# Layer 1 attention of a Flamingo block: low halves of the weights from VectorE to GpSimd, and four changes of order

## The chip, the cores and the metric

The kernel runs on one core of a Trainium2 chip, as one launch. The metric is the device time in microseconds (us), the median of the runs. The engines are named as in the profile: PE (TensorE, matmuls and transposes; PEld its weight loads), DVE (VectorE), ACT (ScalarE), POOL (GpSimd) and SP (SyncE, which here only issues DMAs). Each engine runs its own program in order and meets the others at semaphores. POOL has a DMA queue of its own, for gathers and scatters by index.

## The reference

Input: x of 16 sequences x 128 tokens x 256, a context of the same shape, two layers of weights. All arithmetic is in float32.

```
x = x + tanh(g_xattn[0]) * conv_mix(layernorm(x), k, bias, ctx)       # layer 0: long convolution per head pair
x = x + tanh(g_ffn[0])   * moe(layernorm(x), 8 experts, top 2, plus one shared expert)
x = x + tanh(g_xattn[1]) * mha(layernorm(x), ctx, ctx)                # layer 1: 16 heads of 16, causal mask
x = x + tanh(g_ffn[1])   * lora_ffn(layernorm(x), 8 adapters of rank 16, top 2)

mha:      scores = q k^T / 4, masked with -10000 above the diagonal; softmax; times v
lora_ffn: h_e = silu(x Wup + 2 x Aup_e Bup_e) * (x Wgate + 2 x Agate_e Bgate_e)
          out = (sum_e c_e h_e) Wdown + sum_e 2 (c_e h_e) Adown_e Bdown_e
```

## The kernel before

The kernel has four stages, one for each line above: A (convolution, until about 160 us), B (experts, with a shared one), C (attention, about 392 to 547) and D (the feed-forward with adapters, to the end). The 16 sequences form 4 groups of 4.

**The two halves of a float32 weight.** PE multiplies in a rounded format. To keep float32 accuracy each weight is held as a high part (what the rounded format holds, written by ACT) and a low part (the weight less its high part). The weights of D come from memory as 8 pieces of 960 columns, alternately into two buffers, stg1[0] and stg1[1]. ACT writes the high part of a piece (`c_high`, line 896, w1H) and DVE its low part in two halves of 480 columns (`split_low1`, line 1578, w1L); the second half counts up the semaphore w1L_ready. All this goes on during stage C: per group of sequences, pieces 2g and 2g+1. Stage D waits for all 8.

**Stage C.** A group has 8 steps k, one for each sequence and half of the heads. Step k on PE: the scores of step k+2 (`c_scores`, line 2128, eight matmuls, and two of line 2132 that add the mask), the transpose of the last result (`c_turn_o`, line 2166), the product with the values (`c_values`, line 2153), the transposes of the next step's exp (`c_turn_p`, line 2142). On DVE: `c_shift` finds the maximum of the scores (line 1542), raises it to the mask's value (line 1546) and subtracts it (line 1552). Every second step `c_finish` divides the result and adds it to X (lines 1560, 1561, 1566); PE's next `c_turn_o` waits for line 1561. Between them DVE takes steps of the layernorm of the next group (`norm.take`, many operations on 4 columns, lines 1080 to 1112), and in k = 2, 3, 6 and 7 a half of a split. ACT: exp (line 901), evacuation of the transposes (line 910) and of the result (line 921), the normalised q (`c_norm_one`, line 763), and in k = 1 and 5 the high part of a piece of weights. In the last group ACT also normalises the first sequences for D (`d_norm_one`, line 932) and PE transposes them in k = 4 to 7 (`d_turn_x0`, line 2179); ACT copies each out ahead of its next exp (line 937).

**SP in stage C.** For each half r of a group it issues the keys of the next group (`keys`, line 521, 16 DMAs), its values (`values`, line 525) and the next piece of weights (`weights1`, line 531), in one queue, with the waits written between them:

```
sp.wait_ge(scores_ready, 8 * g + 4 * r + 4)
keys(g + 1, r)
sp.wait_ge(pv_done, 1 + 8 * g + 4 * r + 4)
values(g + 1, r)
weights1(g + 1, r)          # first waits for w1L_ready >= 2 * (g + 1) + r - 1
```

The scores of step 4 of a group are the first that read the keys of r = 1.

**POOL in stage C.** After the expert blocks it issues 32 gathers (line 670) that add the experts' rows to X, two for each sequence, the second after the landing of the first. The last group's start when stage B is done with it. Then it waits for all low parts and copies two small pieces of them (line 705).

Of the kernel before, what the change touches and what calls it, by code (L numbers as in the profile page):

```python
# [17 lines left out]
F32 = mybir.dt.float32  # L18
# [3 lines left out]
ALU = mybir.AluOpType  # L22
# [7 lines left out]
G = 4  # L30
# [25 lines left out]
W1C = W1N // W1K  # L56
# [86 lines left out]
def flamingo_kernel(nc, x, ctx_nat, ctx_half, ctx_t, ctx_one, filt, bias, gates, w0, wr, w1, gw, ramp_in, out):  # L143
    es = ExitStack()
    with es:
# [280 lines left out]
        def _(sp):  # L426
# [89 lines left out]
            def keys(g, r):  # L516

                src = ctx_t[bass.ds(g, 1)].rearrange("a p (k b) t -> (a p) b k t", k=DT)
                for h in range(HH):
                    for b in range(2):  # L520
                        sp.dma_start(kbd[h * HD:(h + 1) * HD, r, b, :, h % 2, :],
                                     src[h * HD:(h + 1) * HD, 2 * r + b, :, :]).then_inc(kbd_loaded[r], 16)
# [5 lines left out]
            def weights1(g, r):  # L528
                if not isinstance(g, int) or g > 0:
                    sp.wait_ge(w1L_ready, 2 * g + r - 1)  # L530
                sp.dma_start(stg1[r], w1[bass.ds(2 * g + r, 1)].rearrange("a p n -> (a p) n")
                             ).then_inc(stg1_loaded[r], 16)
# [8 lines left out]
            with sp.Fori(0, G - 1) as g:  # L541
                for r in range(2):

                    sp.wait_ge(scores_ready, 8 * g + 4 * r + 4)
                    keys(g + 1, r)
                    sp.wait_ge(pv_done, 1 + 8 * g + 4 * r + 4)
                    values(g + 1, r)
                    weights1(g + 1, r)
            def rows(n):
                sp.wait_ge(rows_ready, n + 1)  # L550
                sp.dma_start(rows_d[n], prow).then_inc(rows_stored, 16)
# [20 lines left out]
        def _(pool):  # L572
# [116 lines left out]
            for g in range(G):  # L689
# [3 lines left out]
                for i in (0, 2):  # L693
                    gather(g * BG + i, 0)
                    gather(g * BG + i + 1, 0)
                    for k in (i, i + 1):
                        pool.wait_ge(gathered[0][k], 16 * (g + 1))
                        gather(g * BG + k, 1)

            pool.wait_ge(w1L_ready, W1K)  # L700
            for w in (w1H, w1L):

# [12 lines left out]
        def _(act):  # L715
# [40 lines left out]
            def c_norm_one(g, b):  # L756

                if g == 0 and b % 2 == 0:
                    act.wait_ge(ln_ready, LN_C + b // 2 + 1)
                elif g and b == 0:  # L760
                    act.wait_ge(ln_ready, LN_C + g + 2)
                t = bass.ds(g * BG + b, 1)
                nc.scalar.activation(qn[:, b:b + 1, :], X[:, t, :], ACT.Identity, bias=cnb[:, t], scale=crs[:, t]
                                     ).then_inc(vN_ready, 1)
# [133 lines left out]
            def c_exp(g, k):  # L898
                n = 8 * g + k
                act.wait_ge(shifted, n + 1)  # L900
                nc.scalar.activation(E_[:, k % 2], E_[:, k % 2], ACT.Exp).then_inc(exp_done, 1)  # L901

            def c_evac(g, k):
                n = 8 * g + k
                act.wait_ge(p_turned, n + 1)
                if isinstance(n, int) and n < 2:
                    pass
                else:
                    act.wait_ge(pv_done, 1 + n - 1)
                nc.scalar.activation(PT_[:, k % 2], PTP[:].rearrange("p (h k) -> p h k", h=HH), ACT.Copy  # L910
                                     ).then_inc(pT_ready, 1)
# [55 lines left out]
            for b in range(2):  # L967
                nc.scalar.activation(qT[:, b], bank[2][:, b * D:(b + 1) * D].rearrange("p (k t) -> p k t", k=DT),
                                     ACT.Copy).then_inc(qT_ready, 1)
            c_exp(0, 0)  # L970
            c_evac(0, 0)
            c_exp(0, 1)
            c_norm_one(0, 2)
            for g in range(G - 1):
                c_steps(g, True)
            c_steps(G - 1, False)
# [92 lines left out]
        def _(dve):  # L1069
# [361 lines left out]
            def c_norm(lo, hi):  # L1431

                return norm_steps(hi - lo, lambda b: X[:, lo + b], cst[:, lo:hi], cmv[:, lo:hi], cvar[:, lo:hi],
                                  ctmp[:, lo:hi], crs[:, lo:hi], cnb[:, lo:hi], HD ** -0.5)

            def rows_complete(g, lo=0, hi=BG):

                for i in range(lo, hi):
                    dve.wait_ge(gathered[1][i], 16 * (g + 1))
# [96 lines left out]
            def c_shift(g, k, beside=Steps()):  # L1536

                n = 8 * g + k
                u = k % 2
                dve.wait_ge(scores_ready, n + 1)  # L1540
                S = S_[u][:].rearrange("p (h k) -> p h k", h=HH)
                step.mark(nc.vector.tensor_reduce(mx[:, u], S, AX_X, ALU.max))  # L1542
                found = step.value()
                beside.take(2)
                dve.wait_ge(dve_step, found)
                step.mark(nc.vector.tensor_scalar(mx[:, u], mx[:, u], MASKED, None, ALU.max))
                found = step.value()
                beside.take(2)
                dve.wait_ge(dve_step, found)
                if not (isinstance(n, int) and n < 2):  # L1550
                    dve.wait_ge(p_turned, n - 1)
                nc.vector.scalar_tensor_tensor(out=E_[:, u], in0=S, scalar=MASKED,  # L1552
                                               in1=mx[:, u].unsqueeze(2).to_broadcast([P, HH, P]),
                                               op0=ALU.max, op1=ALU.subtract).then_inc(shifted, 1)
# [16 lines left out]
                return norm_steps(hi - lo, lambda b: X[:, lo + b], pstat[:, lo:hi], pmv[:, lo:hi], pvar[:, lo:hi],  # L1571
                                  ptmp[:, lo:hi], prs[:, lo:hi], pnb[:, lo:hi], None)

            def split_low1(g, r, half):
                n = 2 * g + r
                dve.wait_ge(w1H_ready, n + 1)
                w = W1C // 2
                part = nc.vector.tensor_tensor(w1L[:, n * W1C + half * w:n * W1C + (half + 1) * w],
                                               stg1[r][:, half * w:(half + 1) * w],
                                               w1H[:, n * W1C + half * w:n * W1C + (half + 1) * w].bitcast(F32),  # L1580
                                               ALU.subtract)
                if half:
                    part.then_inc(w1L_ready, 1)

            def c_steps(g, more):
                norm = Steps()
                if not more:
                    dve.wait_ge(qT_turned, BG * G)
                    dve.wait_ge(c_done, B - BG)
                    norm = d_norm(0, BG)  # L1590
                for k in range(8):
                    if more and k == NORM_AT[g]:
                        rows_complete(g + 1)
                        norm = c_norm(BG * (g + 1), BG * (g + 2))
                    if k and (k < 6 or more):
                        c_shift(g + (k + 2) // 8, (k + 2) % 8, norm)
                    if not more and k == 3:
                        norm.take_all()
                        norm = d_norm(BG, B - BG)
                    norm.take((3, 3, 8, 8)[k % 4] if more and g == 0 else 3 if more else 6)  # L1600
                    if k in (2, 3, 6, 7):
                        split_low1(g, k // 4, k % 2)
                    if more and k == (2 if g == G - 2 else 3):
                        norm.take_all()
                    if k and k % 2 == 0:
                        c_finish(g, k // 2 - 1)
                if more:
                    c_shift(g + 1, 2)
                norm.take_all()
                c_finish(g, BG - 1)  # L1610
# [235 lines left out]

            nc.vector.memset(OT, 0.0).then_inc(ot_zeroed, 1)
            c_shift(0, 0)
            c_shift(0, 1)
            rows_complete(0, 2, 4)  # L1850
            norm = c_norm(2, 4)
            norm.take(4)
            c_shift(0, 2, norm)
            norm.take_all()
            for g in range(G - 1):
                c_steps(g, True)
            c_steps(G - 1, False)
# [21 lines left out]
        def _(pe):  # L1879
# [313 lines left out]
            def c_steps(g, more):  # L2193
                for k in range(8):
                    turned = q_turned_in(g, k)
                    if turned:
                        pe.wait_ge(ot_taken, 8 * g + k)
                        c_turn_q(*turned)
                    if k and (k < 6 or more):
                        c_scores(g + (k + 2) // 8, (k + 2) % 8)  # L2200
                    if not more and k in TURN_AT:
                        pe.wait_ge(ot_taken, 8 * g + k)
                        d_turn_x0(TURN_AT.index(k))
                    if k:
                        c_turn_o(g, k - 1)
                    if turned:
                        pe.wait_ge(qT_ready, BG * turned[0] + turned[1] + 1)
                    if not more and k in TURN_AT:
                        pe.wait_ge(x0T_ready, TURN_AT.index(k) + 1)
                    c_values(g, k)  # L2210
                    if k < 7 or more:
                        c_turn_p(g + (k + 1) // 8, (k + 1) % 8)
                if more:
                    c_scores(g + 1, 2)
                c_turn_o(g, 7)
# [267 lines left out]
```

## Time and profile before

| what | us |
|---|---|
| median of 3 runs (lowest, highest) | 806.25 (805.25, 809.4) |
| profiled execution | 806.25 |
| its span, first to last instruction | 804.5 |
| PE busy in the span | 690.5 |
| DVE busy | 580.0 |
| ACT busy | 307.8 |
| POOL busy | 218.1 |

Mean granted clock of PE: 0.943 of the full one. A matmul counts as busy until its modelled end, so PE's share does not say that it is at its peak. What bounds the kernel differs from stage to stage, and the share over the whole span does not tell it: the rows further down are from stage C, which the change touches.

### The profile page before, as it was taken

The page shows a single profiled execution, that of the slowest core. Times are in us where ns is not written, and L with a number is a line of the kernel's source. Part 1 is how long each engine was busy: PE and PEld are TensorE (multiplying, and loading weights), DVE is VectorE, ACT ScalarE, POOL GpSimd, SP SyncE. Part 2 cuts the span into 40 slices and gives each one's busy share as a digit, 9 for nine tenths or more (in the row PEclk, how much of TensorE's full clock was granted, in tenths as well). Part 3 has the DMA queues.
Part 4 walks back from the last instruction along what each step waited for, and adds up shares of the span by engine and source line. Part 5 has one row for each costly group of instructions (what it writes and reads, how often), then busy time and mean ns, then how long its engine had stood idle before and what let it go on. Part 6 is the DMA issues. An engine that isn't in the chain of part 4 may idle for free.

```text
span 804.5 us, 12632 instructions
## 1 busy us (share of the span) xinstructions
PE 690.5 (86%) x4198; PEld 558.8 (69%) x4214; DVE 580.0 (72%) x1250; ACT 307.8 (38%) x542; POOL 218.1 (27%) x238
## 2 busy tenths in 40 slices
PE   2778889889989599999778898877698999999994
PEld 1557667677877499997545565556587888888883
DVE  5789888866776266763758999983679768768664
ACT  2201102037533144442346677753344244343330
POOL 1797787910177200004786000000000000000000
PEclk9999999989999699999968999978799999999997
DMA  8112010023224244423746122101001001010000
GB/s 285 62 46 67 19 40 13 1 84 113 74 95 145 85 122 120 120 81 63 152 70 109 58 88 59 52 1 47 7 1 53 1 27 53 27 51 4 27 0 27
DMA packets 42925, 51.30 MB, mean 64 GB/s; under 512 B 7088, under 2 KB 36976, under 8 KB 42224
## 3 DMA queue, kind: packets, MB, share of 16 engines
q1 hardware_dynamic: 36720, 41.98, 16.7%
q0 software_dynamic: 6144, 8.52, 5.3%
q8 instruction: 36, 0.59, 0.3%
q14 instruction: 25, 0.20, 0.1%
HBM read 36.88 MB, written 13.59 MB: 63 GB/s over the span
## 4 chain that ended last, share of the span: by engine, by line
PE 58%; DVE 19%; issue 7%; ACT 5%; POOL 5%; SPq 4%; DMA 2%; DVEq 0%; POOLq 0%; ACTq 0%
PE bank L2222 24%; PE bank L2071 5%; PE bank L2091 4%; PE bank L2007 4%; PE bank L2142 3%; PE bank L2128 2%; DVE A L1552 2%; POOL A L620 2%; PE bank L2021 2%; DVE small L1542 2%; PE bank L1915 2%; PE bank L1927 1%; POOL R L611 1%; POOL A L625 1%; PE bank L1917 1%
## 5 line engine op out<-in xcount | busy, mean ns | idle before, releaser
L2222 PE MATMUL bank<-R 128*128 128x512 f32 (+3 forms) x1080 | 221.2, 365 | 21.1 <-DVE A L1688 5.9
L2222 PEld LDWEIGHTS bank<-R 128*128 128x128 f32 (+1 forms) x1080 | 183.0, 193 | 56.5 <-issue 7.3
L670 POOL DMA_INDIRECT X<-y_d,A x32 | 50.7, 1583 | 122.2 <-DMA y_d<-A 105.5
L2007 PE MATMUL bank<-R 128*128 128x512 f32 x264 | 67.3, 407 | 0.9 <-DVE R L1510 0.9
L620 POOL TENSOR_TENSOR A<-A 128x256 f32<-128x256 f32 x64 | 58.3, 911 | 9.0 <-DVE A L1170 8.9
L1915 PE MATMUL bank<-A 128*128 128x256 f32 x128 | 43.3, 421 | 19.3 <-issue 7.8
L2007 PEld LDWEIGHTS bank<-R 128*128 128x128 f32 x264 | 50.3, 197 | 11.2 <-DVE R L1510 1.2
L1170 DVE TENSOR_TENSOR A<-bank,A 128x512 f32<-128x512 f32 x64 | 43.8, 684 | 18.7 <-PE bank L1917 15.9
L1159 DVE TENSOR_TENSOR A<-A 128x512 f32<-128x512 f32 x64 | 52.9, 827 | 2.1 <-ACT A L737 2.1
L1704 DVE TENSOR_TENSOR A<-bank,A 128x512 f32<-128x512 f32 (+1 forms) x48 | 33.0, 688 | 28.2 <-PE bank L2222 27.7
L711 POOL TENSOR_TENSOR A<-A 128x512 f32<-128x512 f32 x4 | 5.1, 1287 | 175.8 <-DVE A L1673 175.8
L664 POOL DMA_INDIRECT x_d<-A x32 | 36.8, 1149 | 58.5 <-DVE A L1338 49.1
L2071 PE MATMUL bank<-R 128*128 x234 | 50.9, 356 | 0.7 <-DVE R L1498 0.7
L1542 DVE TENSOR_REDUCE small<-bank 128x8 f32<-128x1024 f32 x32 | 38.9, 1217 | 14.3 <-PE bank L2132 14.3
L2021 PE MATMUL bank<-R 128*128 128x256 f32 (+1 forms) x288 | 41.2, 294 | 9.1 <-DVE R L1428 8.9
L1007 ACT ACTIVATE A<-bank 128x512 f32<-128x512 f32 (+1 forms) x48 | 28.6, 595 | 52.9 <-PE bank L2222 52.6
L625 POOL TENSOR_TENSOR A<-A 128x128 f32<-128x128 f32 x64 | 43.6, 682 | 14.1 <-PE bank L1927 9.3
L2021 PEld LDWEIGHTS bank<-R 128*128 128x128 f32 (+1 forms) x288 | 38.5, 198 | 12.8 <-DVE R L1428 7.1
L1915 PEld LDWEIGHTS bank<-A 128*128 128x128 f32 x128 | 21.1, 197 | 37.6 <-issue 36.4
L2142 PE MATMUL bank<-ident,A 128*128 128x128 f32 x256 | 39.3, 302 | 6.9 <-ACT A L901 6.9
L2142 PEld LDWEIGHTS bank<-ident,A 128*128 128x128 f32 x256 | 31.1, 154 | 15.3 <-issue 8.3
L2071 PEld LDWEIGHTS bank<-R 128*128 128x128 f32 x234 | 39.8, 200 | 1.1 <-issue 1.1
(246 smaller groups left out, 1303.5 us busy)
## 6 DMA issues: line engine op xcount, KB each, us to landing
A<-x_d SPq DMA_DIRECT2D x39, 132.0 KB, 2.1
y_d<-A SPq DMA_DIRECT2D x39, 128.0 KB, 1.7
A<-rows_d SPq DMA_DIRECT2D x4, 1024.0 KB, 4.7
A<-in_w SPq DMA_DIRECT2D x8, 480.0 KB, 3.8
A<-in_w SPq DMA_DIRECT2D x5, 512.0 KB, 3.7
A<-in_ctx_one SPq DMA_DIRECT2D x8, 272.0 KB, 2.8
A<-in_ctx_half SPq DMA_DIRECT2D x8, 256.0 KB, 2.6
A<-in_ctx_nat SPq DMA_DIRECT2D x4, 512.0 KB, 3.8
```

The costliest lines, as they stand in the source:

```text
L620: nc.gpsimd.tensor_tensor(zh[:, u], zr[:, u, :, 0:HALF, :], zr[:, u, :, HALF:, :], ALU.add).then_inc(zh_ready, 1)
L625: nc.gpsimd.tensor_tensor(z2[:, :, :, h * I0:(h + 1) * I0], zh[:, u, :, 0:QUARTER, :], zh[:, u, :, QUARTER:, :], ALU.add).then_inc(z2_read ...
L670: nc.gpsimd.indirect_dma_start(out=X[:, b], out_offset=None, in_=y_d[:, :], in_offset=bass.IndirectOffsetOnAxis(ap=y_slots[:, b, r:r + 1], ...
L1159: nc.vector.tensor_tensor(kv[:, u], vT[:, :, t0:t0 + I0].unsqueeze(3).to_broadcast([P, 8, I0, I0]), c.unsqueeze(2).to_broadcast([P, 8, I0, ...
L1170: nc.vector.tensor_tensor(zr[:, u], yb[u].rearrange("p (q i j) -> p q i j", q=8, i=I0), c.unsqueeze(3).to_broadcast([P, 8, I0, I0]), ALU.m ...
L1542: step.mark(nc.vector.tensor_reduce(mx[:, u], S, AX_X, ALU.max))
L1915: nc.tensor.matmul(y[:, 0:n], diag, kv0, start=True, stop=False, skip_group_check=True)
L2007: mm = nc.tensor.matmul(dst, wX[:, a0:a0 + P], mX[:, k], start=(m == 0), stop=(m == 5))
L2021: mm = nc.tensor.matmul(DN[:, b * D:(b + 1) * D], hX[0:pr, n % 2, b * P:(b + 1) * P], wX[0:pr, a0:a0 + D], start=(j == 0 and m == 0 and b ...
L2071: mm = nc.tensor.matmul(GU[i % 2][:, 0:2 * EF], xX[:, i % 2, k * P:(k + 1) * P], w[:, k, :, :, bass.ds(expert[i] * RANK, RANK)], start=(m ...
L2142: mm = nc.tensor.transpose(PTP[:, h * P:(h + 1) * P], E_[:, k % 2, h], ident[:])
L2222: mm = nc.tensor.matmul(dst, a, m, start=start and n == 0, stop=stop and n == len(prods) - 1, skip_group_check=skip)
```

## The change

There are five edits. DVE's `split_low1` is gone; POOL does the same subtraction, in one operation of 960 columns for each piece, in a loop that stands after all its gathers and ahead of its copies. On SP the load of the next piece of weights moves ahead of the wait for pv_done and of the values. At the start of stage C ACT takes the normalisation of one sequence and the second exp ahead of the first evacuation, and DVE takes the whole norm of two sequences ahead of the second shift, where its steps were spread over the third. On PE, in the last group, `d_turn_x0` stands ahead of the scores (this matters in k = 4 and 5, the only steps that have both).

```diff
@@ SP
                     keys(g + 1, r)
+                    weights1(g + 1, r)
                     sp.wait_ge(pv_done, 1 + 8 * g + 4 * r + 4)
                     values(g + 1, r)
-                    weights1(g + 1, r)
@@ POOL, behind the gathers
+            def split_low1(g, r):
+                n = 2 * g + r
+                pool.wait_ge(w1H_ready, n + 1)
+                dst = bass.ds(n * W1C, W1C)
+                nc.gpsimd.tensor_tensor(w1L[:, dst], stg1[r], w1H[:, dst].bitcast(F32), ALU.subtract
+                                        ).then_inc(w1L_ready, 1)
+            with pool.Fori(0, G) as g:
+                for r in range(2):
+                    split_low1(g, r)
             pool.wait_ge(w1L_ready, W1K)
@@ ACT
             c_exp(0, 0)
+            c_norm_one(0, 2)
+            c_exp(0, 1)
             c_evac(0, 0)
-            c_exp(0, 1)
-            c_norm_one(0, 2)
@@ DVE
-            def split_low1(g, r, half):
-                n = 2 * g + r
-                dve.wait_ge(w1H_ready, n + 1)
-                w = W1C // 2
-                part = nc.vector.tensor_tensor(w1L[:, n * W1C + half * w:n * W1C + (half + 1) * w],
-                                               stg1[r][:, half * w:(half + 1) * w],
-                                               w1H[:, n * W1C + half * w:n * W1C + (half + 1) * w].bitcast(F32),
-                                               ALU.subtract)
-                if half:
-                    part.then_inc(w1L_ready, 1)
...
-                    if k in (2, 3, 6, 7):
-                        split_low1(g, k // 4, k % 2)
...
             c_shift(0, 0)
+            rows_complete(0, 2, 4)
+            c_norm(2, 4).take_all()
             c_shift(0, 1)
-            rows_complete(0, 2, 4)
-            norm = c_norm(2, 4)
-            norm.take(4)
-            c_shift(0, 2, norm)
-            norm.take_all()
+            c_shift(0, 2)
@@ PE
-                    if k and (k < 6 or more):
-                        c_scores(g + (k + 2) // 8, (k + 2) % 8)
                     if not more and k in TURN_AT:
                         pe.wait_ge(ot_taken, 8 * g + k)
                         d_turn_x0(TURN_AT.index(k))
+                    if k and (k < 6 or more):
+                        c_scores(g + (k + 2) // 8, (k + 2) % 8)
```

## Rows read from the trace of the kernel before

**Rows 1.** Table by stretches, 442-474: PE, PEld, DVE, ACT, POOL busy; PEclk; DMA share; GB/s.

```profile
442.00:474.00 32.00, 28.60 (x294) 18.89 (x296) 30.05 (x63) 23.12 (x35) 0.00 (x0) 1.00 0.22 66
```

**Rows 2.** Chain of waits, 440 to 640: start, us, what.

```profile
457.91 0.57 DVE R L1578
...
524.34 0.57 DVE R L1578
```

**Rows 3.** Groups of instructions of DVE: busy us, mean ns, idle before.

```profile
L1578 DVE TENSOR_TENSOR R<-A,R 128x480 fp32r<-128x480 f32 x16 | 10.4, 649 | 1.4 <-ACT R L896 1.4
```

**Rows 4.** Timeline of POOL: start us, us, what, idle before and its releaser.

```profile
429.75 1.84 POOL L670 DMA_INDIRECT X<-y_d,A  x1 [0.30 <-issue]
...
436.02 1.54 POOL L670 DMA_INDIRECT X<-y_d,A  x1 [2.59 <-DMA X<-y_d,A]
437.87 1.54 POOL L670 DMA_INDIRECT X<-y_d,A  x1 [0.30 <-issue]
```

**Rows 5.** Timeline of SP's DMA queue, the same columns.

```profile
414.49 13.00 SPq L521 DMA_DIRECT2D A<-in_ctx_t  x16
427.78 0.41 SPq L525 DMA_DIRECT2D A<-in_ctx_one  x1
430.35 0.35 SPq L531 DMA_DIRECT2D A<-in_w  x1
435.18 12.18 SPq L521 DMA_DIRECT2D A<-in_ctx_t  x16
```

**Rows 6.** Timeline of PE, 424 to 454.

```profile
424.63 0.41 PE L2166 MATMUL bank<-ident,small 128*128 128x128 f32 x2 [2.07 <-DVE A L1561]
...
427.00 2.08 PE L2128 MATMUL bank<-A 32*128 32x256 f32 x8
...
433.35 1.13 PE L2128 MATMUL bank<-A 32*128 32x256 f32 x8
...
451.66 1.13 PE L2128 MATMUL bank<-A 32*128 32x256 f32 x8
```

**Rows 7.** DMA issues: KB each, median us to landing.

```profile
A<-x_d SPq DMA_DIRECT2D x39, 132.0 KB, 2.1
```

**Rows 8.** Lines 620 and 711: ns min/median/max, first and last start, forms.

```profile
L620 POOL TENSOR_TENSOR A<-A x64: 715/728/1732, 26.5 to 158.6; 128x256 f32<-128x256 f32 x64
L711 POOL TENSOR_TENSOR A<-A x4: 1263/1294/1297, 565.2 to 726.4; 128x512 f32<-128x512 f32 x4
```

**Rows 9.** Timeline of DVE, the shifts of steps 4 and 5 of group 1.

```profile
454.21 1.22 DVE L1542 TENSOR_REDUCE small<-bank 128x8 f32<-128x1024 f32 x1
...
459.54 1.22 DVE L1542 TENSOR_REDUCE small<-bank 128x8 f32<-128x1024 f32 x1
```

**Rows 10.** Timeline at 46 (POOL, DVE), and line 1091 as rows 8.

```profile
46.45 0.72 POOL L620 TENSOR_TENSOR A<-A 128x256 f32<-128x256 f32 x1
46.50 0.70 DVE L1137 TENSOR_SCALAR rs<-rs,gate 128x4 f32<-128x4 f32 x1 [0.76 <-POOL rs L631]
...
L1091 DVE TENSOR_SCALAR ve<-mv x2: 170/170/170, 9.1 to 14.0; 128x4 f32<-128x4 f32 x2
```

**Rows 11.** Timelines of ACT, DVE and PE in groups 2 and 3.

```profile
487.65 0.99 ACT L896 ACTIVATE R<-A 128x960 fp32r<-128x960 f32 x1
489.57 0.15 DVE L1107 SCALAR_TENSOR_TENSOR A<-A 128x4 f32<-128x4 f32 x1
492.58 0.41 PE L2166 MATMUL bank<-ident,small 128*128 128x128 f32 x2 [1.59 <-DVE A L1561]
520.86 0.99 ACT L896 ACTIVATE R<-A 128x960 fp32r<-128x960 f32 x1
522.10 0.16 DVE L1105 TENSOR_TENSOR A<-A 128x4 f32<-128x4 f32 x1
```

**Rows 12.** Timelines of PE and ACT, step 4 of the last group.

```profile
529.23 2.08 PE L2128 MATMUL bank<-A 32*128 32x256 f32 x8
530.26 1.08 ACT L932 ACTIVATE A<-X,A 128x256 f32<-128x256 f32 x2
```

## The prediction

> **What bounds the kernel now.** Times are microseconds from the start of the span. The table by stretches comes first: in the attention of layer 1, from 442 to 474, DVE is busy 30.05 of 32 us, PE 28.60, ACT 23.12 and POOL not at all [rows 1]. A step of that stage (one half of the heads of one sequence) is thus held by DVE or by PE, whichever has more to do in it. The chain of waits says in which steps it is DVE: there the split on line 1578 stands on the chain ahead of the reciprocal for which PE waits (457.91, 524.34, and three more such pieces at 423, 463 and 490) [rows 2]. In the last two steps of a group PE and ACT carry the chain. DVE's splits are 16 of 649 ns, 10.4 us in all [rows 3].
>
> Next, what POOL and SP do there. POOL issues gathers until 437.87 + 1.54 = 439.4 and then has nothing to do [rows 4]. SP issues the keys of one half group as 16 small DMAs, which takes it 12.2 to 13.0 us [rows 5]. The keys that the step of scores at 451.66 reads [rows 6] are issued from 435.18 to 447.36 [rows 5]; landing takes about 2.1 us for the small loads whose landing the page gives [rows 7], so they are there at 449.5. There are only some 2 us to spare, on a queue that nothing shows as busy.
>
> **The splits leave DVE.** DVE loses 10.4 us of work. It is worth something only where the split is on the chain: five pieces of 0.57, one each in groups 0, 2 and 3 and two in group 1. Elsewhere the scores come just in time anyway. In the last group DVE also no longer waits for ACT's eighth high part: about 0.25, after which PE waits for ACT.
>
> **The splits on POOL.** One split is now 960 columns. POOL's 256 columns take 0.73 and its 512 columns 1.29 [rows 8], so 960 take 2.3; with the 768-column form of stage A, which DVE disturbs, it would be up to 2.8. POOL runs them after all its gathers. So the first, whose high part has been ready since 420, cannot start at 423.15 as on DVE but only when the last gather is issued. The gather at 429.75 was followed by one at 436.02 that waited 2.59 for a landing, while the values and the weights issued at 427.78 and 430.35 were under way [rows 4, 5]; the change holds those two loads back. I therefore put POOL's freedom between 437.1 and 439.4, at 438, and the first low part at 440.6.
>
> **The order on SP.** This is where I expect the loss. The load of the next weights now stands ahead of the values and waits for w1L_ready. In group 0 SP has issued the first keys by 427.5 and then stands at that wait until 440.6; behind it are queued the weights, the values, and all 16 key DMAs of the second half (now begun at 435.18). Two loads and their gaps are 1.1, so the keys go out from 441.7 to 453.9 and land at about 455.9. The scores that need them began at 451.66 [rows 6]: **+4.2**. Bounds from the same rows: +2.8 (POOL free at 437.1, split 2.3, landing 1.7) to +6.3 (439.4, 2.8, keys 13.0 long, landing 2.1, and gaps a little longer). In PE's program scores, transposes and products of all later steps are queued behind this one, and DVE and ACT wait on them. Whatever the change wins before 451.66 (the new order of normalisation, exp and evacuation at the start of the stage, and two pieces of 0.57) is swallowed, since neither the gathers nor SP depend on it. Those edits cost nothing up to a lateness of some 4 us. In later groups ACT's high part comes a step after the scores and the 12 us of key issue cover POOL's 2.3, so the wait costs nothing again.
>
> After a stand of PE the clock falls. At 424.63 PE had been idle 2.07, and from there to 433 it ran at the lower level: scores of 8 take 2.08 at 427.00 and 1.13 at 433.35, that is 1.2 and 2.4 GHz [rows 6]. The new stand is some 5 us. The scores behind it end 1.4 later than at the high level, of which DVE's own lateness (it began only at 454.21 [rows 9]) hides 0.9: **+0.5**. The next step, DVE-bound now at 459.54 - 454.21 = 5.33, becomes PE-bound at about 6.3: **+1.0**, and its split has no worth there. The step after gives **-0.57**. Bounds for the three together: -1.1 (the clock stays) to +4.
>
> **A lock between POOL and DVE.** POOL's add at 46.45 ran until 47.17. DVE's four-column operation at 46.50 took 0.70, to 47.20, where such an operation has a median of 170 ns alone [rows 10]: it stood until POOL was through. So a split of 2.3 on POOL can stop the small operations of the norm and the adds with two inputs in SBUF, while the large operations that read PSUM run on. In group 2 ACT's high part ends at 488.64; POOL then works from 488.75 to 491.05. DVE reaches a Newton step at 489.57 and stands until 491.05; what remains ahead of PE's transpose (492.58) is 2.3, so PE goes on at 493.5: **+0.9** [rows 11]. In group 3 the high part ends at 521.85 and the Newton step stands at 522.10, so it is held until 524.25, 2.15, less the split saved: **+1.6** [rows 11]. At the two other places (second half of groups 1 and 2) the add to X is held 0.7, half of it hidden: **+0.5**. In group 1's first half the lock falls into the stand. Bounds: from -1.1 (no lock; two splits saved) to +5 (each of the four held 2.3 less what is saved). The Trainium skill, page "SBUF — State Buffer", section "Who interferes with whom", says that a DVE instruction with two SBUF inputs and a GpSimd instruction that reads SBUF exclude each other for the whole instruction. The row at 46.50 agrees. By the rule the sum is as above, without it 4.1 less.
>
> **The transposes of x0 ahead of the scores.** Only steps 4 and 5 of the last group change. Now PE begins the scores at 529.23 while ACT is still at the two norms (530.26, 1.08 for both) [rows 12]. After, PE waits for the first norm, 530.85, transposes (0.6) and starts the scores at 531.4, 2.2 late; the transpose is no longer in the way later, so 1.6 reach the products. In step 5 the norm is there and ACT gets to exp 0.3 earlier. **+1.3**, bounds 0 and +2.2.
>
> **Sum.** 4.2 + 0.5 + 1.0 - 0.57 + 0.9 + 1.6 + 0.5 + 1.3 - 0.25 = +9.2. Not counted: in group 2 PE's idle time would grow from 1.59 to 2.5, and the clock fell after 2.07 at 424.63. If it falls there, two steps take 5.4 and 5.0 in place of 3.4 and 3.6: +3.4. That is even odds; I leave it in the range. The profiled execution took 806.25 (span 804.5 and 1.75 around it), which is also the median. Forecast: 815.5.
>
> **Rivals.**
> Stall without lock. Speaks for it: most DVE time in the stage is in operations that read PSUM, and none is seen beside a POOL operation there. 4.2 + 0.5 + 1.0 - 3 x 0.57 + 1.3 - 0.25 = +5.0: 811.3.
> Small stall, clock up. POOL free at its early bound (+2.8), the idle gaps ahead of 424.63 and before the last group shrink by the split, so PE is not slowed in the last group (-2.4, an estimate: one of its steps takes 6.3 where the same work takes about 3.9 at the higher level), three splits (-1.7), x0 at +0.8, tail -0.25: -0.75, 805.5. Against it: the stand of PE itself is longer than any gap now.
> Faster: SP has enough slack and the relief of DVE decides. This holds if the keys land before PE wants them, so if the first low part is there by 451.66 - 2.1 - 12.2 - 1.1 = 436.3. Then five splits (-2.9), the clock kept in groups 0 and 3 (-1.1 and -2.4), tail -0.25, x0 +1.3: -5.3, 801. Against it: the last gather is issued after 437 in any reading.
>
> **Chances.** Forecast with lock, with or without the second fall of the clock (812 to 820): 0.63. Stall without lock: 0.20. Small stall: 0.12. Faster: 0.05. A measurement of this kernel tells about 0.5% from no change, so slower means above 810.3: all of the first case and most of the second, 0.80; within 0.5%: 0.15; faster: 0.05. The range 809 to 822 leaves out the last two cases and a little above.
>
> **What would show it.** SP: no DMA between about 427.5 and 440, then the weights; keys from about 441.7. PE: idle about 5 us ahead of the scores whose line is 2128 at about 456, and matmuls at 1.2 GHz for some 9 us behind it. POOL: eight splits of 2.3 to 2.8, the first at about 438. DVE: single Newton steps of 1.5 to 2.2 in groups 2 and 3. PE at step 4 of the last group: the transpose of x0 ahead of the scores, with a gap before it. The forecast is wrong if the keys of the second half land before PE reaches them, if the small DVE operations keep their 160 to 170 ns beside POOL, or if the stage becomes shorter than now.

## The result, and the profile after

The changed kernel takes 817.4 us (median of 6 runs, 815.5 to 821.8) where the kernel before took 805.2 in the same session (802.5 to 809.4). The ratio is 1.0163 with a 95% interval of 1.0131 to 1.0195: it is slower by 10.5 to 15.7 us, 13.1 in the middle. The forecast was 815.5 with a range of 809 to 822. The time lies in that range, but its +9.2 is below the interval of the loss, and not all of it came from the places where the sum had put it.

| | before | after |
|---|---|---|
| profiled execution | 806.25 | 818.64 |
| its span | 804.5 | 816.9 |
| from the first scores to the first router matmul (stage C) | 153.5 | 166.3 |
| DVE busy in the span | 580.0 | 581.1 |

DVE gave up 10.4 us of splits and is busy as long as before. The stretch of [rows 1] shows less work done on PE and DVE in the same time, and a granted clock of 0.79 in place of 1.00. The columns are those of rows 1.

```profile
442.00:474.00 32.00, 26.37 (x217) 17.67 (x221) 25.43 (x53) 17.67 (x26) 2.22 (x1) 0.79 0.26 79
```

POOL's timeline (start us, us, what, idle before) shows the first two splits in a row behind the last gather. The last gather ends at 437.3, about the early bound that was read from [rows 4]; the 2.59 wait for a landing is gone. The first split takes 2.8 of the 4.98, so the first low part is there at 439.5.

```profile
435.72 1.54 POOL L670 DMA_INDIRECT X<-y_d,A  x1 [0.88 <-DMA X<-y_d,A]
436.70 4.98 POOL L704 TENSOR_TENSOR R<-A,R 128x960 f32 x2
...
492.31 2.23 POOL L704 TENSOR_TENSOR R<-A,R 128x960 f32 x1 [13.81 <-ACT R L905]
...
530.65 2.22 POOL L704 TENSOR_TENSOR R<-A,R 128x960 f32 x1 [13.88 <-ACT R L905]
```

SP's queue, to set beside [rows 5]: it stands from 424.9 to 439.7, then come weights, values and the keys.

```profile
411.92 13.01 SPq L521 DMA_DIRECT2D A<-in_ctx_t  x16
439.68 0.35 SPq L531 DMA_DIRECT2D A<-in_w  x1
440.33 0.40 SPq L525 DMA_DIRECT2D A<-in_ctx_one  x1
440.99 12.22 SPq L521 DMA_DIRECT2D A<-in_ctx_t  x16
```

DVE's timeline shows what POOL's splits do to it. A 128x256 add takes 425 ns alone and a Newton step 160. Each of these ends 0.02 to 0.3 behind the end of a split.

```profile
437.52 4.45 DVE L1575 TENSOR_TENSOR X<-X,A 128x256 f32<-128x256 f32 x1
...
459.08 1.17 DVE L1102 TENSOR_SCALAR A<-A 128x4 int32<-128x4 int32 x1
...
477.72 1.06 DVE L1575 TENSOR_TENSOR X<-X,A 128x256 f32<-128x256 f32 x1
...
493.05 1.51 DVE L1116 SCALAR_TENSOR_TENSOR A<-A 128x4 f32<-128x4 f32 x1
...
530.70 2.19 DVE L1114 TENSOR_TENSOR A<-A 128x4 f32<-128x4 f32 x1
```

PE's timeline, to set beside [rows 6] (line 2122 is the scores, 2128 before; 2147 the values; 2136 the transposes of exp). The scores of step 4 of group 1 are those at 454.74, with 0.33 of idle time ahead of them and not some 5 (the same gap stands at 450.45, where nothing is waited for, so it need not be a wait). PE had stood before, 2.00 for the values and 1.20 for exp, and from there to about 459 it ran at 1.2 GHz (granted clock 0.50 from 445.7 to 457). But the last key had been issued only at 453.21, 1.53 before these scores, and in the runs further down in which PE plainly waits for keys it goes on 1.49 to 1.60 behind the last issue. So the keys came just as PE did. By this reading the two delays end within about 0.3 of each other, and without the hold on DVE these scores could hardly have begun earlier. In group 2 the scores of step 5 already run slowly; the same scores before took 1.13.

```profile
443.87 0.65 PE L2147 MATMUL bank<-A 128*17 128x128 f32 x16 [2.00 <-DMA A<-in_ctx_one]
445.71 1.97 PE L2136 MATMUL bank<-ident,A 128*128 128x128 f32 x8 [1.20 <-ACT A L910]
...
454.74 2.08 PE L2122 MATMUL bank<-A 32*128 32x256 f32 x8 [0.33 <-issue]
...
492.79 1.88 PE L2122 MATMUL bank<-A 32*128 32x256 f32 x8
```

The chain of waits tells which of the two waits, for the values or for exp, ended last. It goes through the held add, not through a DMA, and the 0.33 ahead of the scores of step 4 is its only piece that can be the keys:

```profile
437.52 4.45 DVE X L1575
...
443.35 1.23 DVE A L1561
...
444.61 1.06 ACT A L910
...
445.71 1.97 PE bank L2136 x8
...
454.41 0.33 issue
454.74 2.08 PE bank L2122 x8
```

For all runs together I use one table, worked out from the timelines of PE: the start of the scores of step (g,k), counted from the run's own first scores, as the difference from before in us. The last column is the first router matmul, where stage C ends.

```
               (0,6)  (1,0)  (1,2)  (1,3)  (1,4)  (1,6)  (2,4)  (2,6)  (3,0)  (3,5)  (3,6)  (3,7) router
after          -1.6   -2.9   -3.1   +1.3   +4.5   +5.5   +4.9   +7.6  +10.1  +10.0  +13.8  +13.7  +12.9
e1_pool_only   -0.8   -2.4   +3.2   +5.9   +5.8   +5.6   +5.1   +7.7  +10.3  +10.2  +11.6  +11.1  +10.9
e2_sp_undone   +0.6   +0.6   +6.0   +6.0   +6.0   +6.8   +6.2   +8.9  +11.0  +10.9  +13.9  +13.9  +13.9
e3_pieces      -0.2   -1.8   -1.8   -0.6   +4.8   +4.8   +4.2   +5.9   +8.2   +8.1  +11.6  +11.5  +10.6
e8_early       -2.9   -1.4   -1.6   +1.3   +1.8   +2.9   +2.3   +4.8   +7.4   +7.2  +10.9  +10.9  +10.0
e10_x0_undone  -0.7   -2.2   +3.1   +3.1   +3.1   +3.9   +3.3   +6.0   +6.6   +6.5   +8.0   +7.8   +7.6
e6b_no_read    -0.2   -1.8   -2.0   -2.0   +1.1   +0.1   -0.4   -0.9   -0.9   -1.0   -0.7   -2.0   -2.9
e9_memset3     -0.5   -2.1   -2.0   -1.6   +2.9   +3.5   +2.9   +4.4   +4.4   +4.3   +6.1   +4.8   +3.9
e11_late_high  +2.1   -0.1   +2.8   +3.4   +3.2   +2.9   +3.1   +2.9   +3.4   +2.9   +2.3   +0.5   +0.2
e4_x0_only      0.0   -0.1   -0.1   -0.1    0.0    0.0    0.0    0.0    0.0    0.0   +0.5   -2.3   -2.1
e5_start_only  -1.0   -0.5   -0.6   -0.5   -0.5   +1.5   +1.3   +3.1   +3.1   +3.1   +2.8   +1.0   +1.0
e7_sp_only     +0.2   +0.2   +0.2   +0.3   +0.3   +0.3   +0.3   +0.3   +0.3   +0.3   +0.3   +0.3   +0.3
e12_all_but    +0.7   +0.6   +0.6   +0.6   +0.5   +0.6   +0.6   +0.6   +0.6   +0.6   +1.1   -1.8   -1.6
```

Each row is one execution, and not always a typical one: those of `e6b_no_read` and `e4_x0_only` are the fastest of their kernels. The times in the text are medians of several, and their ratios are taken against runs of the kernel before on the same chip. Some executions of either kernel are slower throughout, and the ratios leave these out.

### The profile page after: what moved, and what is told of

The parts are those of the page before. It is cut to its first block, busy times and chain, and to the rows that moved or that the text cites. A ratio compares the mean times of both kernels' runs of the same rounds, so it can differ in the third digit from the quotient of the medians.

```text
span 816.9 us, 12649 instructions
## 1 busy us (share of the span) xinstructions
PE 697.7 (85%) x4198; PEld 563.6 (69%) x4214; DVE 581.1 (71%) x1234; ACT 308.1 (38%) x542; POOL 234.1 (29%) x246
## 4 chain that ended last, share of the span: by engine, by line
PE 56%; DVE 19%; issue 7%; POOL 6%; ACT 6%; SPq 4%; DMA 3%; DVEq 0%; POOLq 0%; ACTq 0%
PE bank L2216 22%; PE bank L2065 5%; PE bank L2085 4%; PE bank L2001 4%; PE bank L2136 3%; POOL A L620 2%; PE bank L2122 2%; DVE A L1561 2%; PE bank L2015 2%; DVE small L1551 2%; POOL A L625 2%; PE bank L1909 1%; POOL R L611 1%; PE bank L1921 1%; PE bank L2147 1%
## 5 line engine op out<-in xcount | busy, mean ns | idle before, releaser
L2001 PEld LDWEIGHTS bank<-R 128*128 128x128 f32 x264 | 50.4, 197 | 11.2 <-DVE R L1519 1.2
L2136 PE MATMUL bank<-ident,A 128*128 128x128 f32 x256 | 42.3, 319 | 7.5 <-ACT A L910 7.5
L704 POOL TENSOR_TENSOR R<-A,R 128x960 f32 x8 | 18.4, 2381 | 102.9 <-ACT R L905 102.9
L2136 PEld LDWEIGHTS bank<-ident,A 128*128 128x128 f32 x256 | 33.7, 164 | 16.5 <-issue 8.6
```

Of the source, the lines that this page charges most:

```text
L2001: mm = nc.tensor.matmul(dst, wX[:, a0:a0 + P], mX[:, k], start=(m == 0), stop=(m == 5))
L2136: mm = nc.tensor.transpose(PTP[:, h * P:(h + 1) * P], E_[:, k % 2, h], ident[:])
```

## The experiments

**One edit alone: the splits on POOL.**

```diff
 (the kernel before)
+ POOL: split_low1 in a loop behind the gathers      - DVE: split_low1
```

> The kernel before with one edit: the splits on POOL behind the gathers; SP's order, the start of the stage and the transposes of x0 as before. Theory of the lock (a POOL split stops DVE's add to X and the norm's small steps, and the clock falls behind it): this edit alone is nearly the whole loss, +9 to +12 us over before, with DVE's add held some 2 to 4 us at about 441. Theory of the order on SP (the values or keys stand behind the wait for the low part): the values are issued at 428 as before, so the loss is at most +5.

815.8 us, ratio 1.0116 (1.0085 to 1.0147). One edit of five makes 9.3 us of the 13.1. SP had issued the values at 427.4, as before, and PE waited for no DMA. The hold fell on another operation, the 8-column maximum in the middle of a shift, and lasted over both splits (POOL first, then DVE):

```profile
437.31 4.96 POOL L704 TENSOR_TENSOR R<-A,R 128x960 f32 x2
```

```profile
437.57 4.74 DVE L1555 TENSOR_SCALAR small<-small 128x8 f32<-128x8 f32 x1
```

The table shows the price on the spot: from -2.4 at (1,0) to +5.9 at (1,3). PE's stand is one of 3.98 for line 1570, behind the held maximum:

```profile
444.40 0.66 PE L2162 MATMUL bank<-ident,small 128*128 128x128 f32 x2 [3.98 <-DVE A L1570]
```

So the hold alone is enough for the loss, and the order on SP isn't needed for it. The keys, though, were as late here as in the change, since in the old order too they stand behind the weights that wait for the first low part (SP's queue):

```profile
440.28 0.35 SPq L531 DMA_DIRECT2D A<-in_w  x1
440.89 11.77 SPq L521 DMA_DIRECT2D A<-in_ctx_t  x16
```

What the new order on SP holds back is the values alone.

**All edits but that one.**

```diff
 (the changed kernel)
- POOL: split_low1                                    + DVE: split_low1 in k = 2, 3, 6, 7, as before
```

> The changed kernel with the splits back on DVE: SP's order, the start of the stage and the transposes of x0 as changed. If the splits on POOL are the whole loss: what the three edits gave alone, 805 to 809. If the edits harm one another: 810 or more.

Ratio 1.0007 (0.997 to 1.0045). The other four edits together cannot be told from nothing, though the interval reaches to +3.6 us. Together with the run above this leaves the splits on POOL as the cause of most of the loss.

**SP's order undone in the changed kernel, and alone in the kernel before.**

```diff
                     keys(g + 1, r)
-                    weights1(g + 1, r)
                     sp.wait_ge(pv_done, 1 + 8 * g + 4 * r + 4)
                     values(g + 1, r)
+                    weights1(g + 1, r)
```

> The changed kernel with SP's order of before (values ahead of the weights). Lock theory: the values are there, but PE's transposes at 445.7 wait for exp, which waits for DVE's held add; at most 1 us is won, 816 to 818. Theory of the order on SP: 2 to 5 us come back, 812 to 815, and PE has no idle time for a landing.

> The kernel before with one edit: on SP the weights ahead of the values. The low part comes from DVE at 430 as before, so SP stands from 427.5 to 430.2 and nothing waits for it: 0 (within 0.5 us). If the order itself is bad (the 480 KB ahead of the values): +1 to +3, with PE waiting for the values of group 1.

Undone: 816.0, ratio 1.0126 (1.0103 to 1.015); its interval overlaps that of the change, so it is not shown that anything comes back. The values are there, and PE reaches (1,2) 6.0 late all the same, held by DVE. The keys stand behind the same wait as before this edit (issued from 438.69), so the run tests the values and not the keys. Alone: ratio 1.0008 (0.9982 to 1.0034), and its row in the table is flat. With the low parts made by DVE the order on SP costs nothing that shows (-1.4 to +2.7 us).

**The splits in four pieces.**

```diff
-                nc.gpsimd.tensor_tensor(w1L[:, dst], stg1[r], w1H[:, dst].bitcast(F32), ALU.subtract)
+                for q in range(4):                     # 240 columns each
+                    part = nc.gpsimd.tensor_tensor(...)
```

> The changed kernel with each POOL split cut into four of 240 columns; the same work in all. If DVE gets the port between two pieces, its small steps are held at most 0.7 us in place of 1.5 to 4.45: the last wait in group 0 becomes the one for the values (443.9), groups 2 and 3 lose 1 to 2 us less each, and the clock may stay up: 807 to 813. If POOL's next piece takes the port again, or if the holding comes from POOL's load as a whole, the time is that of the change, 816 to 819.

816.3, ratio 1.0127 (1.0102 to 1.0152): my expectation of 807 to 813 was a miss. Two things are in the traces. In the norm DVE has several small steps in a row, each with two inputs. It gets its turn between two pieces, does one step, and is held by the next piece (DVE's timeline of this run, and the four pieces on POOL):

```profile
493.83 0.63 DVE L1119 SCALAR_TENSOR_TENSOR A<-A 128x4 f32<-128x4 f32 x1
494.50 0.62 DVE L1114 SCALAR_TENSOR_TENSOR A<-A 128x4 f32<-128x4 f32 x1
495.15 0.61 DVE L1117 TENSOR_TENSOR A<-A 128x4 f32<-128x4 f32 x1
```

```profile
493.10 2.65 POOL L706 TENSOR_TENSOR R<-A,R 128x240 f32 x4 [13.20 <-ACT R L908]
```

And in group 0, where the hold did become short (-1.8 at (1,2)), the keys were late after all. PE's timeline of this run has the wait that the prediction had named, at the place it had named, 5.44 long (the trace puts it down to issue; the last key had been issued at 455.0):

```profile
456.52 2.08 PE L2125 MATMUL bank<-A 32*128 32x256 f32 x8 [5.44 <-issue]
```

**The first split ahead of the last four gathers.**

```diff
                 for i in (0, 2):
+                    if g == G - 1 and i == 2:
+                        split_low1(0, 0)
```

> The changed kernel with the first POOL split moved ahead of the last four gathers; the seven others follow behind the gathers. Theory of lateness (SP and the two splits in a row behind the gathers make the stand at 441 to 446): the first low part is there at about 431, values at 433 and keys at 446, one split of 2.3 holds DVE in place of two: 4 to 6 us less than the change, 811 to 813. If only the later locks and clock count: 816 to 818.

818.0, ratio 1.0175 (1.0129 to 1.022), again a miss. The first low part came at 431.3, the values at 432.1, the keys from 432.7, all as expected, and neither was waited for. But there are now two single holds in group 0, of 2.82 at 428.48 and 3.02 at 440.43, in place of one of 4.45:

```profile
428.48 2.82 DVE L1556 TENSOR_SCALAR small<-small 128x8 f32<-128x8 f32 x1
...
440.43 3.02 DVE L1576 TENSOR_TENSOR X<-X,A 128x256 f32<-128x256 f32 x1
```

By the table (1,4) is 2.7 earlier than in the change and the end of the stage 2.9; the medians do not show this.

**POOL writes and does not read.** In the first of these two runs the low halves of layer 1's weights are left out; in the second a 2 stands in their place, as its last memset writes that. They are read in stage D alone, which takes as long as in the change (258.3 and 258.4).

```diff
-                nc.gpsimd.tensor_tensor(w1L[:, dst], stg1[r], w1H[:, dst].bitcast(F32), ALU.subtract)
+                nc.gpsimd.memset(w1L[:, dst].bitcast(F32), 0.0)      # in the second run three in a row, of 0, 1 and 2
```

> The changed kernel with each POOL split replaced by a memset of the same 960 columns of the low part (so the low halves of layer 1's weights are left out). It keeps POOL's place, the semaphores and SP's order, but reads nothing from SBUF. Lock theory: DVE's small steps keep their 160 to 170 ns, the terms of groups 2 and 3 (5.2 and 1.4 us by the table of steps) go, and what is left in group 0 is the wait for the keys, which land at about 452.5: 808 to 812. If POOL's writing holds DVE as well, single small steps are held up to the length of a memset (about 1 us). If keys were never late: 803 to 806.

> The changed kernel with each POOL split replaced by three memsets in a row over the same 960 columns, some 2.8 us, longer than a split (the low halves of layer 1's weights are left out). Same place, same semaphores; it writes SBUF and never reads it. Lock by reading: DVE's small steps stay at 160 to 170 ns and the X adds at 425; the time is that of the run with one memset plus what SP loses by 1.9 us more lateness of the keys, 808 to 814. Lock by POOL's mere activity or by its writes: single small DVE steps of 0.9 or more beside the memsets, and 814 to 818.

Once: 809.3, ratio 1.0032 (1.0005 to 1.0059). Three times: 811.4, ratio 1.0078 (1.0046 to 1.0111). In the second run POOL is busy for 2.81 with each three memsets (6.17 with the first six), longer than a split. The add to X at 441.44 stands in the middle of six memsets and takes 0.42; the Newton steps beside three memsets take 0.16. Only the operation of form TENSOR_SCALAR is held, 0.58 (DVE, then POOL):

```profile
441.44 0.42 DVE L1577 TENSOR_TENSOR X<-X,A 128x256 f32<-128x256 f32 x1
...
494.37 0.16 DVE L1116 TENSOR_TENSOR A<-A 128x4 f32<-128x4 f32 x1
...
495.36 0.58 DVE L1121 TENSOR_SCALAR A<-A 128x4 f32<-128x4 f32 x1
```

```profile
437.93 6.17 POOL L706 MEMSET R<- 128x960 f32 x6
...
493.10 2.81 POOL L706 MEMSET R<- 128x960 f32 x3 [13.22 <-ACT R L907]
```

So two-input steps of DVE stop for POOL's reading and not for its activity. This agrees with the Trainium skill, page "SBUF — State Buffer", section "Who interferes with whom": an instruction of DVE with two SBUF inputs contends with a GpSimd instruction that reads SBUF, "not with one that only writes it".

The lateness of the keys now shows: PE waits ahead of the scores (1,4), 3.04 in the first run and 4.56 in the second, whose keys are issued 3.1 later. How much of what is left of the loss is due to it these runs do not tell, as the edit of x0 (2.4 by itself, below) and the held tensor-scalar steps are in them too. The keys of the first run were issued until 451.51 and PE went on 1.6 later (PE, then SP):

```profile
453.11 1.13 PE L2121 MATMUL bank<-A 32*128 32x256 f32 x8 [3.04 <-issue]
```

```profile
439.74 11.77 SPq L521 DMA_DIRECT2D A<-in_ctx_t  x16
```

**The same splits at another place.**

```diff
 (the kernel before, with the splits on POOL as in the first run)
-                    if k in (1, 5):
+                    if k in ((3, 7) if more else (3, 5)):
                         c_high(g, k // 4)
```

> The kernel before with the splits on POOL, and ACT's high parts in steps 3 and 7 in place of 1 and 5 (3 and 5 in the last group), so that POOL's splits come beside steps in which DVE has no Newton steps of a norm. If the price hangs on what DVE has in hand while POOL reads: the holds of 1.4 to 2.2 us on Newton steps go, 809 to 813 in place of 815.8. If it hangs on the amount of POOL's work: 815 to 817.

805.5 us, ratio 1.0009 (0.9982 to 1.0035): the whole loss of 9.3 is gone, more than I expected. POOL does the same eight splits of 2.2 to 2.8. In group 0 one split holds the 8-column maximum for 2.52 in place of two for 4.74. Behind that a split meets only adds to X, which stand at the end of DVE's step, held up to 1.59, and no Newton step (POOL, then DVE):

```profile
468.81 2.22 POOL L704 TENSOR_TENSOR R<-A,R 128x960 f32 x1 [15.13 <-ACT R L905]
```

```profile
469.72 1.59 DVE L1575 TENSOR_TENSOR X<-X,A 128x256 f32<-128x256 f32 x1
```

The row in the table is at +3.4 by (3,0) and goes down again in the last group, where the clock stayed up and a slow stretch of before is missing. It does not beat the kernel before: DVE's relief is not worth anything that can be measured here. ACT's high parts moved as well, and no run moves them alone, so what that is worth by itself is open.

**The transposes of x0, alone and undone.**

```diff
                     if not more and k in TURN_AT:
                         pe.wait_ge(ot_taken, 8 * g + k)
                         d_turn_x0(TURN_AT.index(k))
                     if k and (k < 6 or more):                    # undone: these two lines ahead
                         c_scores(g + (k + 2) // 8, (k + 2) % 8)
```

> The kernel before with one edit: in the last group the transposes of x0 ahead of the scores. By the prediction +1.3 us (0 to +2.2). By the traces with and without this edit beside the POOL splits, the step from (3,5) to (3,6) is 2.4 us longer with it: +2.4. If the later exp gains what the scores lose: 0.

> The changed kernel with the transposes of x0 behind the scores again. Prediction: 1.3 us come back; by the table of steps 2.4; so 815 to 816.5. If ACT's earlier exp pays for it: no difference, 817.4.

Alone: 809.1, ratio 1.003 (1.0008 to 1.0052), some 2.4 us (0.6 to 4.2). Undone in the changed kernel: 815.8, ratio 1.0124 (1.0079 to 1.017), an interval that overlaps that of the change. In the profiled execution of the run alone PE waits 1.69 for ACT's norm ahead of the transpose, as predicted, yet the clock stayed up there and the stage ended 2.1 earlier; the median over 12 runs went the other way. One profile would have given the wrong sign.

```profile
529.61 0.41 PE L2179 MATMUL bank<-ident,A 128*128 128x128 f32 x2 [1.69 <-ACT A L932]
```

**The start of the stage alone.**

```diff
 ACT:  c_exp(0, 0); c_norm_one(0, 2); c_exp(0, 1); c_evac(0, 0)
 DVE:  c_shift(0, 0); rows_complete(0, 2, 4); c_norm(2, 4).take_all(); c_shift(0, 1); c_shift(0, 2)
```

> The kernel before with one edit: the new order at the start of the stage (the norm of two sequences ahead of the second shift; ACT's normalisation and second exp ahead of the evacuation). Theory: this is a gain of 1 to 3 us that the change swallowed at the stand in group 0, visible at (0,3) and kept to the end; total 802 to 804.5. Rival: it only moves the wait, within 0.5 us of before.

Ratio 0.9997 (0.9972 to 1.0022), so there is no gain that shows, and one of up to 2.3 us is not excluded. The 1.1 won at (0,3) is half gone at (1,0), which speaks for the rival: it moves the wait.

## Why the prediction was right, and where it was not

- **The splits leave DVE: right.** Nothing that a measurement can tell came of it, also where the price of POOL was avoided (805.5 against 805.3).
- **The splits on POOL: right.** 2.2 to 2.3 each (forecast 2.3), the first of a pair 2.8; POOL free at about 437 and the first low part at 439.5 (forecast 438 and 440.6).
- **The order on SP, +4.2: the step that failed.** I had read rightly that SP would stand, that the keys would go out from 441.7 (440.99), and that step 4 of group 1 would then be late: it was, by 4.5. The failure is in the path and in what was called free. The prediction has PE idle for some 5 us ahead of these scores, with all that happens before 451.66 swallowed, and the lock in the first groups falling into that stand. PE was idle there for 0.33. It had lost the time before: the add held from 437.52 for 4.45, then PE's waits for the values (2.00) and for exp (1.20), and the slow stretch behind them, which has the other 4.4 of the 7.6 lost from (1,2) to (1,4). The keys came within 0.33 of that time (so the prediction's own sign of being wrong, that they land before PE reaches them, stays undecided), and either delay alone would have brought these scores to about the same place. In the run with the splits alone the hold does it, with PE 5.8 late at (1,4) and no wait for keys; where the hold was taken away or made short the keys' wait appears: 3.04, 4.56 and 5.44. Of two delays in parallel I priced one and called the other free. And the keys' lateness is not due to the order on SP, under which the prediction has it: it is there in the old order too, with the keys from 440.89.
- **The values.** I had named them in SP's queue and not asked when they are wanted. In the trace of before that is at 446.31. In the change they were issued at 440.33 behind 480 KB of weights and were there at about 443.8, in time for that; but PE was 4.5 ahead of the times of before there (1.4 at its first scores and 3.1 by the table), and wanted them at 441.87.
- **The clock behind the stand: right in kind, not in place.** The stretch at 1.2 GHz ran from 445.7 to about 459, most of it ahead of the scores at 454.74 and not behind them. The three terms to (1,6) came to +5.1 in the sum and +5.5 in the table; as the path was another one, that they agree so well is in part luck.
- **The lock: right, and under-sized.** The Newton step of group 2 was held 1.51 (forecast 1.5), that of group 3 2.19 (forecast 2.15), the adds 1.06 and 1.11. The term for group 3 was +1.6; the table of the run with that edit alone has +1.4. What was missed is the place where two splits follow one another. The row at 46.50, on which the lock was built, is a tensor-scalar step with one tensor as its input, so it could not bear out the rule for two inputs; the held adds and Newton steps do.
- **The second fall of the clock, left out at even odds: it fell.** From (2,4) to (3,0) the change loses 5.2, and so, within 2, do the other runs whose POOL reads beside the Newton steps; the term had +0.9, with +3.4 in the range. In the two memset runs the stretch costs nothing or 1.5, in the run with the splits at another place 0.3. Why the clock falls just there stays open: in the change the scores at 492.79 are slow before PE's gap behind the lock, and one run without any split on POOL (the start of the stage alone) also fell there.
- **x0, +1.3: under-sized.** 2.4 (0.6 to 4.2) by the medians.
- **The sum:** +9.2 forecast, 12.4 between the two profiled executions. Group 2, where the clock fell, is most of the difference. That the time still came within 2 us of the forecast is in part luck: the term with the wrong path came out at its size, and what was under-sized stayed within the range. The rival "stall without lock" is refuted by the held steps; "small stall" and "faster" by the time.

## What to carry to other kernels

Work moved from VectorE to an idle GpSimd is not off VectorE's path: while GpSimd reads SBUF, each VectorE step with two SBUF inputs (and small tensor-scalar steps too) waits until it is through, so place such work beside steps that read PSUM. Here the place decided, not the amount: the same eight splits cost 9 us at one place and nothing measurable at another. When two delays run side by side to about the same point, price both and take the later one, as removing only one gives little back; and of everything queued behind a new wait ask for each item when it is wanted, the earliest first.

## What the runs showed of the hardware

- A VectorE step waits over two queued GpSimd operations (4.45 and 4.74 beside a pair of 4.98), where between four short pieces it got its turn after each (0.61 to 0.63). Why the pair is not parted is open.
- A GpSimd memset does not hold two-input steps (0.42 and 0.16 beside 0.90 long memsets) but holds tensor-scalar steps by up to 0.6.
- PE went on 1.49 to 1.60 after the last of the small key loads was issued, in the three runs in which it waited for them; 2.1 had been assumed from a larger transfer.
- The same stretch of the last group runs at 1.2 or 2.4 GHz in different kernels, worth 2 to 3 us, about as much as the small edits. Their effects can only be read from medians of many runs.
